# Mamba stage of a two-layer vision tower: first B quads fanned out by PE, softplus in single steps, z's tanh in PSUM

### What does this kernel compute?

```python
xc, z = jnp.split(jnp.einsum('bld,ed->ble', x, W_in), 2, axis=-1)
xconv = silu(conv_b + sum(conv_w[:, k] * xp[:, k:k + L, :] for k in range(K)))
proj = jnp.einsum('bld,ed->ble', xconv, W_x)
dtr, Bt, Ct = proj[..., :DT_RANK], proj[..., DT_RANK:DT_RANK + D_STATE], proj[..., DT_RANK + D_STATE:]
dt = softplus(jnp.einsum('blr,dr->bld', dtr, W_dt) + b_dt)
A = -jnp.exp(A_log)
def step(h, inp):                      # scanned over the tokens
    u, d, b, c = inp
    dA = jnp.exp(d[..., None] * A)
    h = dA * h + (d * u)[..., None] * b[:, None, :]
    return h, jnp.einsum('bdn,bn->bd', h, c)
y = (ys + xconv * D) * silu(z)
out = jnp.einsum('bld,ed->ble', y, W_out)
```

### What does the change do?

- PE writes the first two B quads of the first direction to four PSUM banks (a broadcast column of the identity picks the row), and VectorE multiplies units 0 and 1 from there. Their row loads go behind those of the other quads, and the second pair's first weight load goes behind all of the first rows.
- The sigmoid table is loaded ahead of the first copies; relu of the first direction goes to VectorE.
- Softplus is split into four steps with a unit (AT_SOFTPLUS) each, and Pool's products of units 1 and 2 wait for a signal of VectorE.
- z's tanh is written back to its PSUM bank, so that VectorE's z step reads PSUM; constants and bank orders move.

```diff
--- before.py
+++ after.py
@@ -66,9 +66,11 @@
 
 
 
-AT_DT_FIRST, AT_TANH, AT_X, AT_PROJ_PE, AT_PROJ, AT_STEP_PE, AT_STEP, AT_RATIO = 1, 1, 1, 2, 4, 4, (6, 6, 7), 8
-AT_SQUARE, AT_DT = (8, 11), (8, 11)
-AT_Z_PE, AT_Z, AT_ZS = ((0, 3, 7), (8, 10, 11)), ((3, 5, 8), (11, 12, 13)), ((5, 8, 10), (13, 15, 15))
+AT_TANH, AT_X, AT_PROJ_PE, AT_PROJ, AT_STEP_PE, AT_STEP, AT_RATIO = 2, 2, 3, 4, 4, (5, 5, 6), 7
+PE_ROWS = 2
+AT_SQUARE = (7, 9)
+AT_SOFTPLUS = ((1, 1, 2, 2), (7, 8, 9, 10), (11, 12, 13, 14))
+AT_Z_PE, AT_Z, AT_ZS = ((1, 6, 7), (8, 10, 11)), ((3, 7, 8), (9, 11, 12)), ((4, 8, 9), (10, 12, 13))
 AT_OUT_PE, AT_OUT_NEXT = 12, (17, 19)
 
 
@@ -358,8 +360,8 @@
         DECAY, Y_BANK, DU_BANK, SIDE = (0, 2), 4, 5, (6, 7)
         s_tok, s_turn, s_xc, s_cv = stage("tok", "act"), stage("turn", "act", "dve"), stage("xc", "act", "dve"), \
             stage("conv", "dve")
-        s_xp, s_st, s_z, s_out = stage("xproj", "act"), stage("step", "act"), stage("z", "act"), stage("out", "dve")
-        s_xhT = s_turn
+        s_xp, s_st, s_z, s_out = stage("xproj", "act"), stage("step", "act", "dve"), stage("z", "dve"), stage("out", "dve")
+        s_xhT, s_b0 = s_turn, stage("b_quads", "dve")
         for k in (0, 1):
             use(s_tok, k, "act")
         for k, who in ((2, "act"), (3, "dve")):
@@ -368,12 +370,17 @@
             use(s_xc, k, "act")
         for k in (5, 0, 1):
             use(s_cv, k, "dve")
-        for k in (2, 3, 6):
+        use(s_xc, 2, "dve")
+        use(s_xp, 7, "act")
+        for k in (3, 0, 1):
+            use(s_st, k, "dve")
+        for k in (6, 7, 4, 5):
+            use(s_b0, k, "dve")
+        for k in (3, 2):
             use(s_xc, k, "dve")
-        use(s_xp, 7, "act")
-        for k in (4, 5, 3):
-            use(s_st, k, "act")
-        for k in (7, 6, 2):
+        for k in (6, 7):
+            last_user.pop(k)
+        for k in (6, 7, 6):
             use(s_cv, k, "dve")
         side = [0]
 
@@ -386,7 +393,7 @@
             for s in range(2):
                 for c in range(DC):
                     if at == AT_Z_PE[s][c]:
-                        beside(s_z, "act")
+                        beside(s_z, "dve")
             if at == AT_PROJ_PE:
                 beside(s_xp, "act")
             if at == AT_STEP_PE:
...
@@ -535,6 +543,11 @@
 
             return bank(Y_BANK if k < 2 * DC - 1 else LAST_Y_BANK, 128, 0, T)
 
+        def b_quad(p):
+
+            return psum[3 - p][:, :].rearrange("p (b x) -> p b x", b=2)[:, :, 0:2 * T].rearrange(
+                "p b (n t) -> p b n t", n=2)
+
         def decay_of(at):
             return psum[DECAY[at % 2] // 2][:, 0:WIDE]
 
@@ -620,7 +633,7 @@
                 if s > 0:
                     pair_load(EARLY_SLOTS - 1)
                 sp.wait_ge(rows_stored, 16 * (s + 1))
-                order = ((0, 0), (1, 0), (2, 0), (3, 0), (0, 1), (1, 1), (2, 1), (3, 1)) if s == 0 else \
+                order = ((2, 0), (0, 1), (3, 0), (1, 1), (0, 0), (1, 0), (2, 1), (3, 1)) if s == 0 else \
                     ((0, 0), (1, 0), (0, 1), (2, 0), (1, 1), (3, 0), (2, 1), (3, 1))
                 for p, is_c in order:
                     used = UNITS * s - QUADS + p + 1
@@ -636,10 +649,9 @@
                 w2_load(p)
 
             pair_load(0)
-            w1_load(1)
             s_tok.wait_filled(sp, NT - 1)
             state_rows(0)
-            w2_load(1)
+            pair_load(1)
             for p in range(2, EARLY_SLOTS - 1):
                 pair_load(p)
             state_rows(1)
@@ -653,7 +665,7 @@
             sp.wait_ge(summed, UNITS + 1)
             w2_load(EARLY_SLOTS + 2)
             w1_load(EARLY_SLOTS + 3)
-            sp.wait_ge(z_ready, 2 * DC)
+            s_z.wait_taken(sp, 2 * DC - 1)
             sp.wait_ge(times_b, ALL_UNITS - 3)
             sp.wait_ge(times_c, ALL_UNITS - 3)
             w2_load(EARLY_SLOTS + 3)
@@ -755,6 +767,8 @@
                 if c == 0:
                     pool.wait_ge(c_loaded[p], 16 * (s + 1))
                 pool.wait_ge(scanned, at + 1)
+                if at in (1, 2):
+                    pool.wait_ge(pool_may_go, at)
                 pool.tensor_tensor(hbuf[:, at % SLOTS, :], hbuf[:, at % SLOTS, :],
                                    flat(c_rows[p]), ALU.mult)\
                     .then_inc(times_c, 1)
@@ -881,13 +895,9 @@
 
             def z_tanh_out(s, c):
                 i = DC * s + c
-                if s == 0:
-                    act.wait_ge(x_ready, DC + c + 1)
-                else:
-                    act.wait_ge(z_ready, c + 1)
                 s_z.wait_filled(act, i)
-                act.activation(zs[s][:, c, :], place(s_z, i), ACT.Copy, scale=0.5)
-                act.activation(tanh_t[:, c, :], place(s_z, i), ACT.Tanh, scale=0.5).then_inc(s_z.taken["act"], 1)
+                own.then(act.activation(zs[s][:, c, :], place(s_z, i), ACT.Copy, scale=0.5))
+                act.activation(place(s_z, i), place(s_z, i), ACT.Tanh, scale=0.5).then_inc(z_tanh, 1)
 
             def step_out(s, c):
                 i, b_c = DC * s + c, dt_b[s][:, c:c + 1]
@@ -913,27 +923,37 @@
             def du_out(k):
 
                 act.wait_ge(du_ready, (1, 2, 2, 3, 4, 4)[k])
-                if k >= 1:
-                    act.wait_ge(times_b, QUADS * k)
+                act.wait_ge(times_b, max(QUADS * k, PE_ROWS))
                 act.activation(bank(DU_BANK, 128, 0, T), du[k // DC][:, k % DC, :], ACT.Copy).then_inc(du_copied, 1)
 
             for i in range(NT):
                 act.wait_ge(xh_ready, i + 1)
                 copy_out(s_tok, i, h[:, i, :], bank(s_tok.at[i], TILE, 0, D))
             copy_out(s_xhT, 0, xhT[:, 0, :], place(s_xhT, 0, CH))
+            act.wait_ge(xc_edges_zeroed, 1)
+            load_table(ACT.Sigmoid)
             xc_out(0)
             for c in range(1, DC):
                 xc_out(c)
             for c in range(DC):
                 x_tanh_out(0, c)
             copy_out(s_xp, 0, proj[0], place(s_xp, 0, 64))
-            step_out(0, 0)
-            ratio(0, slice(0, 1))
+
+            def first_abs(c):
+                s_st.wait_filled(act, c)
+                own.step(act.activation(e_t[:, c, :], place(s_st, c), ACT.Abs, bias=dt_b[0][:, c:c + 1]))
+
+            def first_ratio(some):
+                own.wait()
+                act.activation(e_t[:, some], e_t[:, some], ACT.Sigmoid, scale=-1.0, bias=act_c[:, 2:3])\
+                    .then_inc(ratio_ready, 1)
+
+            first_abs(0)
+            first_ratio(slice(0, 1))
             step_squares(0, slice(0, 1), 0)
             for c in range(1, DC):
-                step_out(0, c)
-            ratio(0, slice(1, 3))
-            du_out(0)
+                first_abs(c)
+            first_ratio(slice(1, 3))
             load_table(ACT.Exp)
 
             def decay_unit(at):
@@ -945,8 +965,10 @@
                 if at >= 2:
                     act.wait_ge(scanned, at - 1)
                 dA = decay_of(at)
+                if at < 2:
+                    s_st.wait_taken(act, DC - 1)
                 if at == 1:
-                    s_cv.wait_taken(act, 2 * DC - 1)
+                    s_xc.wait_taken(act, 2 * DC - 1)
                 if at % UNITS < 2:
                     act.activation(steps_of(dA)[:, :, (TOKENS - 1) * s], ident[:, 0:QUAD * IMAGES], ACT.Copy, scale=0.0)
                 for j in range(QUAD):
@@ -960,8 +982,10 @@
                 decay_unit(at)
                 if at % QUADS == QUADS - 1 and at // QUADS + 1 < 2 * DC:
                     du_out(at // QUADS + 1)
+                if at == 1:
+                    step_squares(0, slice(1, 3), 1)
+                    du_out(0)
                 if at == AT_TANH:
-                    step_squares(0, slice(1, 3), 1)
                     for c in range(DC):
                         x_tanh_out(1, c)
                 if at == AT_PROJ:
@@ -1193,17 +1217,25 @@
                     .then_inc(x_ready, 1)
 
             def z_silu(s, c):
-                s_z.wait_taken(dve, DC * s + c)
-                STT(zs[s][:, c, :], tanh_t[:, c, :], 1.0, zs[s][:, c, :], ALU.add, ALU.mult).then_inc(z_ready, 1)
-
-            def softplus(s, some, n):
-                dve.wait_ge(squares_ready, 2 * n + 1)
-                own.then(STT(dt[s][:, some], dt[s][:, some], ATANH[0][0], e_t[:, some], ALU.add, ALU.mult))
-                dve.wait_ge(squares_ready, 2 * n + 2)
-                own.then(STT(dt[s][:, some], g_t[:, some], ATANH[1][0], dt[s][:, some], ALU.add, ALU.mult))
-                TT(dt[s][:, some], dt[s][:, some], relu_t[:, some], ALU.add).then_inc(dt_ready, 1)
-                dve.wait_ge(dt_ready, n + 1)
-                TT(du[s][:, some], dt[s][:, some], xconv[s][:, some], ALU.mult).then_inc(du_ready, 1)
+                dve.wait_ge(z_tanh, DC * s + c + 1)
+                STT(zs[s][:, c, :], place(s_z, DC * s + c), 1.0, zs[s][:, c, :], ALU.add, ALU.mult)\
+                    .then_inc(s_z.taken["dve"], 1)
+
+            def softplus_part(s, some, n, part):
+
```

(86 more changed lines are left out.)

### Where does the old version spend its time?

One profiled execution on the slowest core, in us unless ns is written; L12 is line 12 of the kernel. 1 busy time (PEld: TensorE's weight loads), 2 busy tenths in 40 slices (PEclk: granted clock), 3 DMA queues, 4 the chain that ended last, 5 costly groups with the idle time before them and its releaser, 6 DMA issues.

```text
span 415.6 us, 6837 instructions; the slowest of 8 cores (407.8 to 415.6 us)
## 1 busy us (share of the span) xinstructions
PE 317.8 (76%) x2738; PEld 254.9 (61%) x2738; DVE 175.6 (42%) x367; ACT 119.0 (29%) x315; POOL 84.1 (20%) x136
## 2 busy tenths in 40 slices
PE   7991565877889788788865657566786898899997
PEld 6880554876777345464544334433682896689996
DVE  0754999999966111100110000000378456606101
ACT  1667289655402111101100000000142002335230
POOL 1910475556600100000000000001463103000000
PEclk9997699688999899999996787889696999999999
DMA  8966999899894499999999999999999500000000
GB/s 194 283 226 191 285 319 355 213 281 339 302 325 177 169 291 318 335 347 337 344 337 342 346 342 324 341 345 308 223 225 217 124 0 2 0 2 2 0 2 14
DMA packets 18731, 94.79 MB, mean 228 GB/s; under 512 B 4068, under 2 KB 5579, under 8 KB 10636
## 3 DMA queue, kind: packets, MB, share of 16 engines
q1 hardware_dynamic: 18700, 94.35, 73.1%
HBM read 94.15 MB, written 0.20 MB: 227 GB/s over the span
## 4 chain that ended last, share of the span: by engine, by line
PE 43%; DMA 22%; DVE 21%; issue 7%; ACT 4%; SPq 2%; POOL 0%; DVEq 0%; ACTq 0%; POOLq 0%
PE ps L1512 40%; DMA arena<-in_e_w 17%; DVE arena L1239 4%; DVE arena L1231 3%; DMA arena<-bc_rows 2%; DMA arena<-in_channel 2%; ACT arena L855 1%; DMA bc_rows<-arena 1%; PE ps L1744 1%; ACT ps L954 1%; PE ps L1520 1%; ACT arena L1003 1%; DVE arena L1203 1%; SPq L592 1%; DVE stats L1127 1%
## 5 line engine op out<-in xcount | busy, mean ns | idle before, releaser
L1512 PE MATMUL ps<-arena 128*32 128x192 f32 (+14 forms) x1936 | 189.4, 396 | 53.3 <-DMA arena<-in_e_w 19.9
L1512 PEld LDWEIGHTS ps<-arena 128*32 128x32 f32 (+11 forms) x1936 | 138.8, 138 | 89.4 <-issue 69.5
L1512 PE MATMUL ps<-arena,ident 128*128 128x196 f32 (+1 forms) x204 | 50.7, 408 | 23.8 <-POOL arena L758 17.7
L1512 PE MATMUL ps<-ident 128*128 128x128 f32 x438 | 60.4, 294 | 1.6 <-POOL ident L715 1.6
L1512 PEld LDWEIGHTS ps<-ident 128*128 128x128 f32 x438 | 57.1, 208 | 6.5 <-issue 4.7
L1512 PEld LDWEIGHTS ps<-arena,ident 128*128 128x128 f32 (+1 forms) x204 | 42.6, 229 | 30.0 <-POOL arena L758 20.0
L855 ACT ACTIVATE arena<-ps 128x384 f32<-128x384 f32 (+9 forms) x40 | 16.8, 430 | 152.0 <-PE ps L1512 128.2
L1338 DVE COPY arena<-ps 128x384 f32<-128x384 f32 x16 | 8.9, 557 | 121.7 <-PE ps L1512 121.7
L758 POOL TENSOR_TENSOR arena<-arena 128x784 f32<-128x784 f32 x22 | 41.9, 1904 | 48.6 <-DVE arena L1239 48.6
L1239 DVE TENSOR_TENSOR_SCAN arena<-ps,arena 128x784 f32<-128x784 f32 x24 | 42.6, 1780 | 0.0
L954 ACT ACTIVATE ps<-arena 128x192 f32<-128x192 f32 x96 | 34.9, 413 | 20.5 <-DVE arena L1239 20.5
(11 more groups left out here) (200 smaller groups left out, 199.0 us busy)
## 6 DMA issues: line engine op xcount, KB each, us to landing
arena<-in_e_w SPq DMA_DIRECT2D x63, 1152.0 KB, 24.9
arena<-bc_rows SPq DMA_DIRECT2D x16, 392.0 KB, 7.2
arena<-in_mlp_w SPq DMA_DIRECT2D x10, 576.0 KB, 18.2
arena<-in_e_w SPq DMA_DIRECT2D x2, 576.0 KB, 36.0
arena<-in_patches SPq DMA_DIRECT2D x2, 294.0 KB, 4.9
arena<-in_tok_w SPq DMA_DIRECT2D x2, 288.0 KB, 4.1
arena<-in_fwd_w_in SPq DMA_DIRECT2D x1, 576.0 KB
arena<-in_bwd_w_in SPq DMA_DIRECT2D x1, 576.0 KB
```

The lines of the kernel that those rows point to most:

```text
L1512: return pe.matmul(dst, lhsT, rhs, start=start, stop=stop)
```

### What were the times without the change?

| | |
|---|---|
| median of 3 runs | 419.58 us (419.47 to 419.8) |
| profiled execution, its own time | 417.34 us |
| its span, slowest core (cores: 407.8 to 415.6) | 415.6 us |
| busy PE / VectorE / ScalarE / Pool | 76% / 42% / 29% / 20% |
| TENSOR_TENSOR with B, L1231, and scan, L1239 | 960 and 1780 ns, 24 each |
| Pool's product with C, L758 | 1904 ns, 22 |
| table load of ScalarE ahead of the first sigmoid | 1.28 us |
| last scan ends, last gating of y | 114.9 us, 118.87 us |
| HBM traffic | 94.79 MB, 228 GB/s over the span |

### What happened to the run time?

The edit cost 1.1% of the run time.

The changed kernel takes 422.42 us (median of 7 runs, 422.08 to 425.06), the kernel before beside it 419.58 us: 1.0106 times as long, with a 95% interval of 1.0081 to 1.0132. It is slower by about 1%. The profiled execution took 422.09 us, its slowest core 420.4 us.

The account below looks back on a forecast made before the run. VectorE was taken to set the pace around the change, with unit 12 held by its B rows. About 1 us at unit 12, 1.6 of the last softplus block and 0.3 of a z step gave 3 us: 416.4 us, range 411.8 to 419.0.

Parts of the forecast that it names:

- the first scan starts 6 us earlier: Start of VectorE's scans: without the B rows' trip through HBM the first scan starts near 32.6 instead of 39.02 us.
- single softplus steps save 3 us in the first block and 3 in the later ones: Softplus on VectorE: holding Pool and spreading steps saves about 1.5 us for each step that took 2.10 instead of 0.54.
- the second direction's B rows hold unit 12 near 76 us: Row loads behind weight loads: the rows should still land near 76 us, so most of VectorE's gain will not arrive.
- The lead of 7 to 8 us: VectorE ahead of unit 12: it arrives 7 to 8 us earlier and waits there for the B rows.
- 1 at unit 12: Unit 12, first of the second direction: about 1 us of VectorE's gain remains there.
- 1.9 behind it: Behind unit 12: 1.6 us saved in the last softplus block and 0.3 by a z step moved ahead.
- the change passes to the end: From the scans to the experts: the 3 us reach the end, since the DMA idles from 134 to 140 us.
- The strongest way to the other side: Tanh not in the sigmoid table: two more loads (2.6 us) ahead of the projection, unit 12 about 2 us late, 420.8 us.

### Why was the prediction wrong?

In this part a unit is one of the 24 pieces of the scan; unit 12 is the first of the second direction. The last gating is the product that ends the scans, the dispatch stands between it and the experts, and a slot holds one pair of expert weights. Times are means over the eight cores where no core is named.

The forecast was 416.4 us, 3 us faster; the kernel became about 1% slower (1.0106, again 1.0081 on a second chip). **The main cause: the gain on VectorE ahead of unit 12 turned into waits for ScalarE (5.5 us), so that unit 12's scan starts no earlier (82.3 us, before 82.1). Three softplus steps went behind that scan, and from it to the last gating it is now 37.1 us instead of 35.0. TensorE (PE) then runs the dispatch at half clock, which takes 21.0 us instead of 19.8. The weights that wait for an expert slot are issued at 140.3 us instead of 137.0.** Of these 3.3 us, 2.1 are the scans (last gating 119.3 instead of 117.2) and 1.2 the dispatch. From there the weights stream at the same 339 GB/s in both kernels, and the last expert group comes 4.7 us later. Where the other 1.3 us arise is open: the first expert group takes 1.2 us longer, but where spare matmuls shortened it by 1.1 us (in the changed kernel with some softplus steps moved earlier) the last group was copied no earlier (289.3 us, without them 289.1).

These parts make up the 4.75 us between the two traced executions. The traced execution of the kernel before was 2.2 us faster than its median, and the medians differ by 2.8 us; which part is smaller there is not shown. On a third chip the last gating came 1.1 us later in the changed kernel's scans than in those of the kernel before (119.9 and 118.8), not 2.1.

- The forecast: the first scan starts 6 us earlier. It starts 2.4 us earlier (34.9 instead of 37.2). VectorE no longer waits for rows from HBM; that wait was 5.5 us on the slowest core, from which the term was read, but 3.2 in the mean and under 0.4 on two cores. And the fan-out of the B rows stands on PE ahead of two of the second direction's input products. VectorE's copy of the first of them now waits for PE, 2.25 us on three cores and 4.04 on the slowest, where PE runs at half clock from 27 us on. The softplus and relu steps that the first decay needs stand behind that copy; from it to the first scan it is 5.1 us on every core. The term was read off VectorE's idle time alone, without asking which wait comes next.
- The forecast: single softplus steps save 3 us in the first block and 3 in the later ones. In the first block the steps do fall from 2.1 to 0.57 us, but unit 1's product and three steps of the convolution moved in between, and from the first scan to that of unit 3 it is 13.7 us, before 13.4. Of the two drawn-out steps of the later blocks one is short now (0.54 instead of 2.10), one still takes 1.82, behind Pool. And the long steps had covered ScalarE's table switch. Without them ScalarE, which stands 4.8 us for the projection (PE's sum ahead of it waits 4.1 us for the held Pool) and then loads two tables (2.56 us), sets the pace: VectorE waits 5.5 us for it between 40 and 114 us, where it waited not at all. With the two loads taken away the scan of unit 8 came 3.0 us earlier; with the projection put back to its old place 2.0 (each beside the changed kernel's scans on the same chip).
- The forecast: the second direction's B rows hold unit 12 near 76 us. That there is such a wall is right, but the changed kernel hardly reaches it: unit 12's product stands at 78.68 us on the slowest core with no wait for rows, and one core alone waits (0.74 us). In the kernels where ScalarE was relieved it appears, up to 6.0 us without the table loads and up to 4.0 with the earlier projection, and takes back part of what was gained: scan 12 came 1.6 and 0.9 us earlier. With the earlier projection the store was issued 5.4 us sooner and the row loads behind it no sooner (69.0 us beside 68.5), as a store that sits behind the weights would do. ScalarE, the rows and VectorE's own work end within a few microseconds of each other there, so that freeing one uncovers the next. The lead of 7 to 8 us with which VectorE was to meet the wall is not the sum of its terms either (6, 3 and 1.5 make 10.5); the forecast does not hang on it.
- The step that failed: of the forecast 3 us, 1 at unit 12 and 1.9 behind it (1.6 of the softplus block, 0.3 of a z step). Unit 12's scan gained nothing, and the 1.9 us have the wrong sign. The old block stood between unit 12's product and its scan, and I counted from the product. Counted from the scan, which did not move, three of four steps are new work behind it: 0.46 us each (84.84 to 85.30), and the copy of du that needs the last one makes VectorE wait 0.40. The last gating also starts 0.4 us later behind PE's sum (it waits 2.57 us, before 2.21); why is open. The z step did save its 0.3. Together (1.4 + 0.4 + 0.4 - 0.3) that is 1.9 of the 2.0 us between 37.1 and 35.0. With the last block's four steps in units 9 to 12 instead of 11 to 14 it was 35.6, but scan 12 then came 2.6 us later, since two steps in a row stand behind Pool (2.20 us).
- The forecast: the change passes to the end, since the DMA idles until the experts free slots. Right, and so the loss passes as well: last expert group 4.7 us later, profiled execution 4.75.
- The forecast put PE's clock at nothing. At 137 us the same 32 matmuls take 3.59 us instead of 2.30:

```profile
136.21 2.30 PE L1512 MATMUL ps<-arena 128*32 128x384 f32 x32 [1.19 <-POOL arena L775]
```

```profile
137.15 3.59 PE L1574 MATMUL ps<-arena 128*32 128x384 f32 x32 [1.19 <-POOL arena L789]
```

  The first line is the kernel before, the second the changed one. The code and the idle time ahead are the same; the clock fell 16.3 to 17.1 us behind the last gating on 8 of 8 cores (before on 2 of 8). With spare matmuls in PE's gaps all eight cores kept the full clock and needed 19.4 us. With a gating 1.2 us later (the earlier softplus steps) the dispatch kept it as well, and that kernel took 1.0046 times the time before, beside 1.0081 of the changed one on that chip (1.0016 to 1.0077 and 1.0058 to 1.0104, which overlap). The page "TensorE: Matmul & The Clock Gate" of the Trainium skill, Part 1: The HAM clock gate, lists a half and a full state of the clock, 1.2 and 2.4 GHz; the trace agrees: it stood at 0.50 (1.2 GHz) from 30 to 39 us on the slowest core and at 1.00 (2.4 GHz) in the stretches that were not slowed.
- The strongest way to the other side, tanh missing in the sigmoid table, did not happen: ScalarE loads no table between 16.24 and 29.27 us, and the tanh at 21.85 runs without one. The Trainium skill, "ScalarE: Activation LUTs", section Table sets: the hidden batching unit, lists tanh in the sigmoid set; the trace agrees. The 420.8 us put on this case do not follow from its terms: unit 12 late by 2 us, less the 1.9 behind it, makes about 419.7.

What stays open: how much of the time each part costs. In the traces the half clock is 1.2 us of dispatch and 1.2 of the first group. On one chip the spare matmuls removed it and the kernel was level with the one before (0.9986, 0.9952 to 1.0019), but there the kernel without the table loads and the one with the earlier projection were level too (1.0009 and 1.0002), and the unedited change was not run; on another chip spare matmuls on top of the earlier softplus brought nothing that can be told. With spare matmuls in both kernels, so that dispatch and first group are equal, the changed one still issues its first weights 1.1 us later. Why the clock fell at this point in every core of the changed kernel, and not before, was not tried; the time of the gating alone does not decide it, since with the earlier projection cores with a gating at 116.3 and at 121.6 us had half clock and one with 120.1 had not. The fan-out, the tanh of z in PSUM and the new bank order were not undone singly, so what each of them costs is open too.

### To carry to other kernels

Long steps of one engine can be the cover for another's work: before they are shortened, add up what the next engine (here ScalarE: decays, copies, a table switch) must do in the same stretch, and what the DMA must bring. Moving steps across the point at which several engines meet is no neutral move: behind it, where one engine alone sets the pace, each step costs its full time. And when a stage moves, look at the granted clock of the next one on all cores.

### What was not expected of the hardware?

- The same dispatch code had half clock on 2 of 8 cores with the last gating at 117.2 us (mean), on 3 with 118.3 (without the table loads), on 5 with 119.1 (with the earlier projection), on 8 with 119.3 (two runs on two chips) and on none with 120.4.
- Which VectorE step stands behind Pool is a matter of order: with the earlier softplus steps the first step behind the scan of unit 9 takes 0.34 us, the next one 2.20. The Trainium skill, "SBUF — State Buffer", section SBUF: two separate sides, describes the port pair that VectorE and GpSimd share as an exclusive lock, held for the whole instruction; the trace agrees, 2.20 us beside a Pool product of 1.9 us.
- The same kernel before takes 419.6, 419.9 and 423.3 us on three chips.
